# Convolution taps spread over ScalarE and GpSimd, and one reduce for the absolute maximum, in the last stage of an 8-core layer kernel

## The chip, the cores and the metric

The kernel runs on the 8 cores of one Trainium2 chip. The metric is device time in microseconds (us), from the start of the program to its end on the slowest core; lower is better. Each core works on its own half of one of the four sequences (2048 of 4096 rows), with no traffic between cores.

## The reference

One layer: a gated recurrent block with a post-norm, then a feed-forward block with quantized linear layers. Only the second half is touched by the change. Cut to what matters:

```python
def act_quant(x):                      # one scale for each row of x
    scale = 127.0 / clip(max(abs(x), axis=-1), 1e-5)
    return clip(round(x * scale), -128, 127) / scale
def bit_linear(x, w): ...              # act_quant(x) times ternary w
h = bit_linear(x, w1)                  # 1024 -> 4096 channels
h = depthwise_conv1d(h, conv_w, conv_b)   # 3 taps along time, for each channel
h = silu(h)
y = bit_linear(h, w2)                  # 4096 -> 1024: needs the row's max(abs(h)) first
x = layernorm(x + y)
```

The second `bit_linear` can start on a row only when the absolute maximum over all its 4096 channels is known.

## The kernel before

It is written by hand: each engine has its own function with its instructions in a fixed order, and counters (semaphores) between them. **Stage B** (up to about 660 us) is the recurrent block in split bf16, with the quantization of the weights beside it. **Stage C** (`pe_stage_c`, `dve_stage_c`, `act_stage_c`, `pool_stage_c`) is the feed-forward block. Its 2048 rows are cut in 8 groups (`NG`) of 256 time positions (`GW`); a group's 4096 channels are 32 chunks of 128 partitions, and a **step** `i` handles two chunks. So a group has 16 steps (`NP`), there are 128 steps with work on the first layer, and `p` is the step's place in its group. In step `i`:

- TensorE (`pe_m1`) computes two chunks of the first layer into `ps_m1[i % 2]`: 16 matmuls of 258 columns.
- VectorE (`dve_evict`) scales them into `hpre[i % 2]`, two chunks of 258 columns with the neighbours that the convolution needs. It may overwrite a buffer only when all taps of step `i - 2` have read it.
- ScalarE (`act_tap`) makes the centre tap with the bias, one instruction for each chunk, into `sc_a[i % 2]`.
- VectorE (`dve_conv`, called for step `i - 1`) adds the left taps (L1107) and the right taps (L1115), two instructions each.
- ScalarE (`act_silu`, step `i - 1`) applies silu into `hact` (L1451), a ring of 24 slots of two chunks, and makes the absolute values `habs` (L1455).
- VectorE (`dve_max`, step `i - 2`) keeps a running maximum `rmax2` of `habs` (L1170) and folds it into `rmax` at the end of the group (L1176).

When a group `q` has its maximum, TensorE transposes it (L843, at step `MXP` = 4 of the next group), VectorE reduces it and makes the scales (`dve_mx`, one step later), and TensorE spreads them over partitions into `ps_s` (L821). Then VectorE quantizes the group's `hact` in eight pieces (`dve_quant`, L1153, at the steps in `QUANT_AT`), ScalarE casts each to bf16 (`act_cast`, L1462), and from step 10 of that group on TensorE runs the second layer beside the first (`pe_m2`, L769): eight matmuls of 512 columns in each step, so that 128 rows of output (`tn`, two in a group) take eight steps. VectorE takes each finished half of 512 columns out of `ps_o` and adds the residual (`dve_o_half`, L1187); the matmuls that overwrite that half wait for it (`o_ev`). The layer norm of the output rows is done by ScalarE (`act_o_square`, `act_o_norm`) and by small operations of GpSimd (`pool_stage_c`), which otherwise has no work in this stage.

Three last tiles of the first half of the layer (the "ladder": `dve_tile`, `act_tile`, `pool_tile`) run in the first 33 steps of stage C.

The order on VectorE in a step is what the loop of `dve_stage_c` says: mx, quant, evict, taps, max, output half, ladder.

Of the kernel before, what the change touches and what calls it, by code (L numbers as in the profile page):

```python
# [49 lines left out]
MXP = 4  # L50
# [4 lines left out]
NSTEP = M2_STEP + NP * NG + 3  # L55
# [96 lines left out]
def build_nc():  # L152
# [653 lines left out]
    def pe_stage_c(pe):  # L806
# [6 lines left out]
        for i in range(M2_STEP + NP * NG + 1):  # L813
            L, p = divmod(i, NP)
            q, u = L - 1, i - M2_STEP
            if p == MXP + 1 and 0 <= q < NG:
# [8 lines left out]
            if L < NG:  # L825
                pe_m1(pe, L, p)
# [272 lines left out]
    def dve_conv(v, n):  # L1099
        p = n % NP  # L1100
        for i in range(2):
            m = 2 * p + i
            k = 2 * n + i
# [14 lines left out]
    def dve_evict(v, L, p):  # L1118
# [13 lines left out]
    def dve_mx(v, q):  # L1132
# [3 lines left out]
        v.tensor_reduce(ac[:, 0:2], ps_t[:, 0:GW].rearrange("p (c t) -> p c t", c=2),  # L1136
                        AX, OP.max).then_inc(mx_v, 1)
# [21 lines left out]
    def dve_max(v, L, p):  # L1159
        n = NP * L + p  # L1160
        v.wait_ge(h_abs, n + 1)
        c = (NP + 1) * L + p
        if p == 0:
            if L >= 1:
                v.wait_ge(h_max, c)
            v.tensor_scalar(rmax2[:], habs[n % 2][:], 1e-5, None, OP.max
                            ).then_inc(h_max, 1)
        else:
            v.wait_ge(h_max, c)
            v.tensor_tensor(rmax2[:], rmax2[:], habs[n % 2][:], op=OP.max  # L1170
                            ).then_inc(h_max, 1)
# [19 lines left out]
    def dve_stage_c(v):  # L1191
# [8 lines left out]
        for i in range(NSTEP):  # L1200
            L, p = divmod(i, NP)
            q = L - 1
            if p == MXP + 1 and 0 <= q < NG:
                dve_mx(v, q)
            if p in QUANT_AT and 0 <= q < NG:
                dve_quant(v, q, QUANT_AT[p])
            if i < NP * NG:
                dve_evict(v, L, p)
            if 1 <= i <= NP * NG:
                dve_conv(v, i - 1)  # L1210
            if 2 <= i <= NP * NG + 1:
                dve_max(v, *divmod(i - 2, NP))

# [219 lines left out]
    def act_tap(a, n):  # L1433
# [4 lines left out]
        for i in range(2):  # L1438
# [310 lines left out]
```

## Time and profile before

| | |
|---|---|
| median of 3 runs | 1220.99 us (1220.83 to 1223.44) |
| the profiled execution: span of its slowest core (core 7) | 1220.9 us |
| spans of the other seven cores | 1210.8 to 1219.5 us |
| TensorE busy, whole span | 1103.6 us (90%) |
| VectorE busy | 811.3 us (66%) |
| ScalarE busy | 792.7 us (65%) |
| GpSimd busy | 229.5 us (19%) |

The span runs from the first to the last instruction of a core, and the shares are shares of the span. The rows below are of core 7, the slowest. In a timeline the first number is the start in us from the start of the span, the second how long the group of instructions ran. Instructions on one engine overlap by some 0.07 to 0.1 us when one follows the other directly, so what an instruction takes from an engine's time is the distance from one start to the next. Names of buffers have no number in the rows: `ps_m` is `ps_m1[0]` or `ps_m1[1]`.

### The profile page before, as it was taken

What the parts mean: (1) busy time and instruction counts of PE and PEld (TensorE: products, weight loads), DVE (VectorE), ACT (ScalarE), POOL (GpSimd) and SP (SyncE); (2) the same over time, 40 slices, a digit from 0 to 9 for tenths busy, and PEclk for the clock granted to TensorE, in tenths of its full rate; (3) what the DMA queues carried; (4) which work ended last, traced back from release to release, by engine and by line L of the source; (5) the groups of instructions that cost most, each with busy time, mean ns of one, the idle gap of its engine ahead of it and who ended that gap; (6) DMA issues with size and microseconds to landing.
All of it is one profiled execution on the core that took longest, in us unless ns stands there. A gap on an engine that the chain in (4) does not pass through costs nothing.

```text
span 1220.9 us, 26330 instructions; the slowest of 8 cores (1210.8 to 1220.9 us)
## 1 busy us (share of the span) xinstructions
PE 1103.6 (90%) x8622; PEld 846.2 (69%) x8622; DVE 811.3 (66%) x1502; ACT 792.7 (65%) x1248; POOL 229.5 (19%) x375
## 2 busy tenths in 40 slices
PE   5978999999999899899999665889999999999986
PEld 4457888988888788888887444556565656565633
DVE  4227554342526547466653998989898989898950
ACT  4147548586754747558463876978686878787842
POOL 0024012011212535354341111000000000000011
PEclk9899999999999999999999987999999999999999
DMA  8578768777653866776659210212021211210101
GB/s 249 174 224 271 227 186 249 211 242 244 211 182 89 238 186 203 245 227 230 170 193 259 83 53 28 53 36 61 36 61 36 60 37 43 55 35 36 35 35 69
DMA packets 85302, 169.74 MB, mean 139 GB/s; under 512 B 31796, under 2 KB 48855, under 8 KB 85168
## 3 DMA queue, kind: packets, MB, share of 16 engines
q1 hardware_dynamic: 77520, 146.60, 40.1%
q10 hardware_dynamic: 7648, 21.47, 5.1%
q8 instruction: 70, 1.15, 0.4%
q14 instruction: 64, 0.52, 0.1%
HBM read 138.41 MB, written 29.64 MB: 138 GB/s over the span
## 4 chain that ended last, share of the span: by engine, by line
PE 56%; DVE 15%; issue 13%; ACT 8%; DMA 3%; DVEq 1%; SPq 1%; POOL 1%; ACTq 1%; POOLq 0%
PE ps_a L714 10%; PE ps_a L715 10%; PE ps_a L716 10%; PE ps_o L769 8%; PE ps_m L788 7%; DVE hpre L1126 3%; DVE sc_a L1107 3%; DVE rmax L1170 2%; DVE sc_a L1115 2%; DMA stream<-w1t_f 2%; PE ps_a L684 2%; PE ps_a L686 2%; PE ps_a L685 2%; ACT sc_a L1440 1%; PE ps_tr L591 1%
## 5 line engine op out<-in xcount | busy, mean ns | idle before, releaser
L788 PE MATMUL ps_m<-r1qg,w1q 128*128 128x258 bf16 x2048 | 255.7, 280 | 27.9 <-DVE hpre L1126 27.9
L788 PEld LDWEIGHTS ps_m<-r1qg,w1q 128*128 128x128 fp8e4 x2048 | 202.5, 100 | 82.2 <-issue 34.3
L769 PE MATMUL ps_o<-w2q,hq_b 128*128 128x512 fp8e4 x1024 | 242.4, 381 | 13.7 <-DVE o_t L1187 10.6
L769 PEld LDWEIGHTS ps_o<-w2q,hq_b 128*128 128x128 bf16 x1024 | 98.5, 98 | 121.3 <-issue 27.7
L1440 ACT ACTIVATE sc_a<-hpre,s_convb,s_cw 128x256 f32<-128x256 f32 x256 | 139.0, 590 | 59.4 <-DVE hpre L1126 56.3
L714 PE MATMUL ps_a<-X_hi,Wout_hi 128*128 128x256 bf16 (+1 forms) x448 | 123.5, 276 | 12.4 <-DVE X_lo L1081 12.4
L715 PE MATMUL ps_a<-X_lo,Wout_hi 128*128 128x256 bf16 (+1 forms) x448 | 123.6, 276 | 0.0
L716 PE MATMUL ps_a<-X_hi,Wout_lo 128*128 128x256 bf16 (+1 forms) x448 | 123.2, 275 | 0.0
L715 PE MATMUL ps_a<-X_lo,Win_hi 128*128 128x256 bf16 (+1 forms) x448 | 122.0, 272 | 0.0
L715 PE MATMUL ps_a<-pB_l,WD_hi 128*128 128x256 bf16 (+1 forms) x448 | 122.0, 272 | 0.0
L714 PE MATMUL ps_a<-pB_h,WD_hi 128*128 128x256 bf16 (+1 forms) x448 | 122.0, 272 | 0.0
L714 PE MATMUL ps_a<-X_hi,Win_hi 128*128 128x256 bf16 (+1 forms) x448 | 121.9, 272 | 0.0
L716 PE MATMUL ps_a<-X_hi,Win_lo 128*128 128x256 bf16 (+1 forms) x448 | 121.7, 272 | 0.0
L716 PE MATMUL ps_a<-pB_h,WD_lo 128*128 128x256 bf16 (+1 forms) x448 | 121.6, 272 | 0.0
L1107 DVE SCALAR_TENSOR_TENSOR sc_a<-hpre,s_cw,sc_a 128x256 f32<-128x256 f32 x256 | 115.4, 490 | 0.8 <-ACT sc_a L1440 0.8
L1115 DVE SCALAR_TENSOR_TENSOR sc_a<-hpre,s_cw,sc_a 128x256 f32<-128x256 f32 x256 | 111.7, 476 | 0.3
L1088 DVE SCALAR_TENSOR_TENSOR zS<-ps_a,s_boutc,zS 128x256 f32<-128x256 f32 (+1 forms) x64 | 30.3, 483 | 114.9 <-PE ps_a L716 105.6
L1126 DVE SCALAR_TENSOR_TENSOR hpre<-ps_m,dqs 128x516 f32<-128x516 f32 x128 | 88.0, 688 | 23.6 <-PE ps_m L788 22.8
L1451 ACT ACTIVATE hact<-sc_a 128x512 f32<-128x512 f32 x128 | 79.9, 625 | 35.4 <-DVE sc_a L1115 34.4
L1455 ACT ACTIVATE habs<-hact 128x512 f32<-128x512 f32 x128 | 80.6, 630 | 19.5 <-ACT hact L1451 1.3
L1588 POOL CAST tb<-tk 128x1024 fp8e4<-128x1024 int16 x64 | 74.5, 1164 | 98.3 <-DVE tk L1031 68.7
L1153 DVE SCALAR_TENSOR_TENSOR hq_i<-hact,ps_s 128x1024 int16<-128x1024 f32 x64 | 77.4, 1213 | 10.5 <-PE ps_s L821 9.3
(173 smaller groups left out, 2071.2 us busy)
## 6 DMA issues: line engine op xcount, KB each, us to landing
stream<-w1t_f SPq DMA_DIRECT2D x64, 512.0 KB, 7.1
stream<-w2t_f SPq DMA_DIRECT2D x64, 512.0 KB, 5.4
stream<-xo_fm SPq DMA_DIRECT2D x16, 520.0 KB, 6.6
stream<-xq_fm SPq DMA_DIRECT2D x16, 520.0 KB, 4.8
xtm<-x_tm ACTq DMA_DIRECT2D x16, 512.0 KB
r_hbm<-ab ACTq DMA_DIRECT2D x16, 512.0 KB
o_t<-r_hbm SPq DMA_DIRECT2D x16, 512.0 KB, 3.3
out_tm<-o_t SPq DMA_DIRECT2D x16, 512.0 KB, 2.6
```

The source lines that it names most:

```text
L714: pe.matmul(od, W_hi[ph][:, wc:wc + 128], mh, start=(k == 0), stop=False)
L715: pe.matmul(od, W_hi[ph][:, wc:wc + 128], ml, start=False, stop=False)
L716: mm = pe.matmul(od, W_lo[ph][:, wc:wc + 128], mh, start=False, stop=(k == 7 and ph != 1))
L769: mm = pe.matmul(ps_o[:, nh * 512:(nh + 1) * 512], hq_b[g % 2][:, c * GW + si * 128:c * GW + si * 128 + 128], w2q[:, c * H + nh * 512:c * ...
L788: mm = pe.matmul(ps_m1[n % 2][:, i * 512:i * 512 + HW], w1q[:, c * DH + m * 128:c * DH + m * 128 + 128], r1qg[L % 2][:, c * RQW + 1:c * RQ ...
L1107: v.scalar_tensor_tensor(sa, h[:, 0:GW], s_cw[:, m:m + 1], sa, OP.mult, OP.add).then_inc(conv_c, 1)
L1115: v.scalar_tensor_tensor(sa, h[:, 2:2 + GW], s_cw[:, 64 + m:65 + m], sa, OP.mult, OP.add).then_inc(conv_d, 1)
L1126: v.scalar_tensor_tensor(hpre[n % 2][:].rearrange("p (c t) -> p c t", c=2), ps_m1[n % 2][:].rearrange("p (c t) -> p c t", c=2)[:, :, 0:HW] ...
L1153: v.scalar_tensor_tensor(hq_i[J % 2][:].rearrange("p (c t) -> p c t", c=4), hact[:, c0:c0 + 1024].rearrange("p (c t) -> p c t", c=4), 1.0, ...
L1440: a.activation(sc_a[n % 2][:, i * GW:(i + 1) * GW], hpre[n % 2][:, i * HW + 1:i * HW + 1 + GW], AF.Identity, bias=s_convb[:, m:m + 1], sca ...
L1451: a.activation(hact[:, c0:c0 + 2 * GW], sc_a[n % 2][:], AF.Silu).then_inc(conv_s, 1)
L1455: a.activation(habs[n % 2][:], hact[:, c0:c0 + 2 * GW], AF.Abs).then_inc(h_abs, 1)
```

## The change

The left taps go from VectorE to ScalarE: after the centre taps of step `n`, `act_tap` multiplies the left columns of `hpre` by their weight into a buffer `t_left`, of which there is one. GpSimd adds `t_left` to `sc_a` in one instruction of 512 columns (`pool_conv`), and VectorE adds the right taps only. The pass that made absolute values and its buffers are gone. In place of a running maximum in every step, every fourth step VectorE reduces the last eight chunks in the ring by one instruction that takes absolute values on the way (`dve_max`); it reads one column of all eight chunks, which lie 256 words apart, and then the next column. At the group's end one more instruction joins the four partial results to two, TensorE transposes four blocks in place of two, and `dve_mx` reduces over both. The transposes come one step earlier (`MXP` = 3), and the spreading of the scales behind the first layer's matmuls of its step, no longer ahead of them. On VectorE the order in a step becomes: evict, mx, max, quant, output half, ladder, taps. GpSimd's loop now goes by steps too: the sum first, then the small operations of the norm and of the ladder; the last pass of the norm on ScalarE is a step later.

```diff
-MXP = 4
+MXP = 3
...
     def pe_stage_c(pe):
...
+            if L < NG:
+                pe_m1(pe, L, p)
-            if p == MXP + 1 and 0 <= q < NG:
+            if p == MXP + 2 and 0 <= q < NG:
                 pe.wait_ge(mx_v, 3 * q + 2)
...
-            if L < NG:
-                pe_m1(pe, L, p)
...
             if p == MXP and 0 <= q < NG:
-                pe.wait_ge(h_max, (NP + 1) * (q + 1))
+                pe.wait_ge(h_max, 5 * (q + 1))
...
-                for si in range(2):
-                    tr = pe.transpose(ps_t[:, si * 128:(si + 1) * 128],
-                                      rmax[:, si * 128:(si + 1) * 128], s_idf[:])
+                for b in range(4):
+                    tr = pe.transpose(ps_t[:, b * 128:(b + 1) * 128],
+                                      rmax2[:, b * 128:(b + 1) * 128], s_idf[:])
...
     def dve_conv(v, n):
         p = n % NP
+        v.wait_ge(conv_c, n + 1)
         for i in range(2):
...
-            v.wait_ge(conv_a, k + 1)
-            v.scalar_tensor_tensor(sa, h[:, 0:GW], s_cw[:, m:m + 1], sa, OP.mult, OP.add
-                                   ).then_inc(conv_c, 1)
...
-            v.wait_ge(conv_c, k + 1)
             v.scalar_tensor_tensor(sa, h[:, 2:2 + GW], s_cw[:, 64 + m:65 + m], sa, OP.mult,
                                    OP.add).then_inc(conv_d, 1)
...
+    def dve_max(v, L, b):
+        n = NP * L + 4 * b + 3
+        c0 = ((n - 3) % (RING // 2)) * 2 * GW
+        r = rmax4[:, b * GW:(b + 1) * GW]
+        v.wait_ge(conv_s, n + 1)
+        if b == 0 and L >= 1:
+            v.wait_ge(mx_tr, L)
+            v.wait_ge(h_max, 5 * L)
+        v.tensor_reduce(r, hact[:, c0:c0 + 8 * GW].rearrange("p (c t) -> p t c", c=8), AX,
+                        OP.max, apply_absolute_value=True).then_inc(h_max, 1)
+        if b == 3:
+            v.wait_ge(h_max, 5 * L + 4)
+            v.scalar_tensor_tensor(rmax2[:], rmax4[:, 0:2 * GW], 1e-5,
+                                   rmax4[:, 2 * GW:4 * GW], OP.max, OP.max
+                                   ).then_inc(h_max, 1)
...
     def dve_stage_c(v):
...
+            if i < NP * NG:
+                dve_evict(v, L, p)
             if p == MXP + 1 and 0 <= q < NG:
                 dve_mx(v, q)
+            if i - 2 in range(3, NP * NG, 4):
+                dve_max(v, *divmod((i - 2) // 4, 4))
             if p in QUANT_AT and 0 <= q < NG:
                 dve_quant(v, q, QUANT_AT[p])
-            if i < NP * NG:
-                dve_evict(v, L, p)
-            if 1 <= i <= NP * NG:
-                dve_conv(v, i - 1)
-            if 2 <= i <= NP * NG + 1:
-                dve_max(v, *divmod(i - 2, NP))
-
             for nh in range(2):
...
             if i < LADDER_STEPS:
                 dve_tile(v, NSLOT + i)
+            if 1 <= i <= NP * NG:
+                dve_conv(v, i - 1)
...
     def act_tap(a, n):
...
+        if n >= 1:
+            a.wait_ge(conv_c, n)
+        for i in range(2):
+            m = 2 * p + i
+            a.activation(t_left[0][:, i * GW:(i + 1) * GW],
+                         hpre[n % 2][:, i * HW:i * HW + GW], AF.Copy,
+                         scale=s_cw[:, m:m + 1]).then_inc(conv_l, 1)
...
     def act_silu(a, n):
...
         a.activation(hact[:, c0:c0 + 2 * GW], sc_a[n % 2][:], AF.Silu).then_inc(conv_s, 1)
-        a.wait_ge(conv_s, n + 1)
-        if n >= 2:
-            a.wait_ge(h_max, (NP + 1) * ((n - 2) // NP) + (n - 2) % NP + 1)
-        a.activation(habs[n % 2][:], hact[:, c0:c0 + 2 * GW], AF.Abs).then_inc(h_abs, 1)
...
+    def pool_conv(gp, n):
+
+        gp.wait_ge(conv_l, 2 * n + 2)
+        gp.wait_ge(conv_a, 2 * n + 2)
+        gp.tensor_tensor(sc_a[n % 2][:], sc_a[n % 2][:], t_left[0][:], op=OP.add
+                         ).then_inc(conv_c, 1)
...
     def pool_stage_c(gp):
...
+        for i in range(NSTEP):
+            if i < NP * NG:
+                pool_conv(gp, i)
...
+            if i < LADDER_STEPS:
+                pool_tile(gp, NSLOT + i)
```

What this moves, at the two places on which the prediction rests. First VectorE, in step `p` = 9 of a group in the middle. Before (`hpre` is the evict, `sc_a` the taps, `rmax` the running maximum, `hq_i` the quant, `o_t` the output half):

```order
L1153 SCALAR_TENSOR_TENSOR hq_i_135<-hact,ps_s 128x1024
L1126 SCALAR_TENSOR_TENSOR hpre_125<-ps_m_1,dqs_137 128x516
L1107 SCALAR_TENSOR_TENSOR sc_a_126<-hpre_124,s_cw,sc_a_126 128x256 x2
L1115 SCALAR_TENSOR_TENSOR sc_a_126<-hpre_124,s_cw,sc_a_126 128x256 x2
L1170 TENSOR_TENSOR rmax_130<-rmax_130,habs_129 128x512
L1187 SCALAR_TENSOR_TENSOR o_t_139,tcl_55<-ps_o,acol_53,o_t_139 128x512
```

The same step in the changed kernel:

```order
L1118 SCALAR_TENSOR_TENSOR hpre_125<-ps_m_1,dqs_136 128x516
L1160 TENSOR_REDUCE rmax_129<-hact 128x256
L1146 SCALAR_TENSOR_TENSOR hq_i_134<-hact,ps_s 128x1024
L1176 SCALAR_TENSOR_TENSOR o_t_138,tcl_55<-ps_o,acol_53,o_t_138 128x512
L1106 SCALAR_TENSOR_TENSOR sc_a_126<-hpre_124,s_cw,sc_a_126 128x256 x2
```

The evict is now first, the taps (one pair) last, and between them stand the reduce over eight chunks, the quant and the output half.

Second TensorE, around the transposes of the maximum. Before (`ps_m` is the first layer, `ps_o` the second, `ps_t` the transposes, `ps_s` the spreading of the scales):

```order
L788 MATMUL ps_m_0<-r1qg_122,w1q 128x258 x16
L769 MATMUL ps_o<-w2q,hq_b_132 128x512 x8
L843 MATMUL ps_t<-s_idf,rmax 128x128 x2
L821 MATMUL ps_s<-s_idf,acol_53 128x128 x2
L788 MATMUL ps_m_1<-r1qg_122,w1q 128x258 x16
```

In the changed kernel:

```order
L769 MATMUL ps_o<-w2q,hq_b_131 128x512 x8
L843 MATMUL ps_t<-s_idf,rmax_128 128x128 x4
L788 MATMUL ps_m_0<-r1qg_122,w1q 128x258 x16
L769 MATMUL ps_o<-w2q,hq_b_131 128x512 x8
L788 MATMUL ps_m_1<-r1qg_122,w1q 128x258 x16
L823 MATMUL ps_s<-s_idf,acol_53 128x128 x2
```

Between the transposes and the `ps_s` matmuls there was nothing; now a step and the next step's first-layer matmuls lie between them.

## Rows read from the trace of the kernel before

**Rows 1.** Busy time by stretch: the three parts of stage C, core 7.
```profile
660.60:757.81 97.21, 60.84 (x472) 47.23 (x471) 87.58 (x170) 69.44 (x113) 12.43 (x25) 0.88 0.26 78
757.81:1157.11 399.30, 373.19 (x2516) 247.03 (x2517) 372.35 (x749) 313.09 (x512) 34.03 (x91) 0.99 0.15 44
1157.11:1220.92 63.81, 49.35 (x228) 21.81 (x225) 23.67 (x43) 24.41 (x31) 6.99 (x28) 0.97 0.16 58
```
Columns: stretch, its length, then busy us (x instructions) of PE, PEld, DVE, ACT, POOL; TensorE's granted clock, DMA share, GB/s.

**Rows 2.** Timeline of TensorE over one group; in brackets the idle time before.
```profile
1017.92 1.93 PE L788 MATMUL ps_m<-r1qg,w1q 128*128 128x258 bf16 x16
...
1025.15 1.94 PE L788 MATMUL ps_m<-r1qg,w1q 128*128 128x258 bf16 x16
...
1028.65 1.94 PE L788 MATMUL ps_m<-r1qg,w1q 128*128 128x258 bf16 x16
...
1056.75 0.68 PE L821 MATMUL ps_s<-s_idf,acol 128*128 128x128 f32 x4 [2.32 <-DVE acol L1142]
...
1079.58 1.93 PE L788 MATMUL ps_m<-r1qg,w1q 128*128 128x258 bf16 x16
```

**Rows 3.** Waits, 780 to 1165 us: waiter, releaser, total us, times, longest.
```profile
ACT hact L1451 <- DVE sc_a L1115: 28.5, 61, 0.8
...
PE ps_s L821 <- DVE acol L1142: 14.0, 6, 2.4
PE ps_o L769 <- DVE o_t L1187: 8.1, 19, 1.2
```

**Rows 4.** Timeline of VectorE in the same group.
```profile
1019.03 0.74 DVE L1187 SCALAR_TENSOR_TENSOR o_t<-ps_o,acol,o_t 128x512 f32<-128x512 f32 x1
...
1020.84 0.69 DVE L1126 SCALAR_TENSOR_TENSOR hpre<-ps_m,dqs 128x516 f32<-128x516 f32 x1
1021.44 0.87 DVE L1107 SCALAR_TENSOR_TENSOR sc_a<-hpre,s_cw,sc_a 128x256 f32<-128x256 f32 x2
...
1023.02 0.68 DVE L1170 TENSOR_TENSOR rmax<-rmax,habs 128x512 f32<-128x512 f32 x1
1023.63 1.21 DVE L1153 SCALAR_TENSOR_TENSOR hq_i<-hact,ps_s 128x1024 int16<-128x1024 f32 x1
```

**Rows 5.** Timeline of ScalarE in the same group.
```profile
1030.10 1.23 ACT L1474 ACTIVATE o_t<-o_t,tcl 128x1024 f32<-128x1024 f32 x1
1031.23 1.08 ACT L1440 ACTIVATE sc_a<-hpre,s_convb,s_cw 128x256 f32<-128x256 f32 x2
1032.22 0.61 ACT L1451 ACTIVATE hact<-sc_a 128x512 f32<-128x512 f32 x1
1032.98 0.63 ACT L1455 ACTIVATE habs<-hact 128x512 f32<-128x512 f32 x1
1033.52 1.07 ACT L1440 ACTIVATE sc_a<-hpre,s_convb,s_cw 128x256 f32<-128x256 f32 x2
```

**Rows 6.** Groups by line, whole span: ScalarE with one per-partition scale and no bias.
```profile
L1404 ACT ACTIVATE stream<-stream,trec 128x1024 f32<-128x1024 f32 x64 | 72.4, 1136 | 7.4 <-DMA stream<-w1t_f 5.8 <-ACT ab L1351 1.5
```

**Rows 7.** Groups by line: GpSimd's sum in stage B, VectorE's reduce of contiguous words.
```profile
L1527 POOL TENSOR_TENSOR xtm<-xtm,s_betb 128x1024 f32<-128x1024 f32 x16 | 37.7, 2358 | 45.5 <-DMA xtm<-x_tm 45.5
...
L1016 DVE TENSOR_REDUCE lc<-ab 128x1 f32<-128x1024 f32 x16 | 19.4, 1213 | 0.9 <-ACT ab L1344 0.9
```

**Rows 8.** Timeline where GpSimd's sum meets VectorE's taps.
```profile
692.34 2.36 POOL L1527 TENSOR_TENSOR xtm<-xtm,s_betb 128x1024 f32<-128x1024 f32 x1
...
692.57 2.81 DVE L1107 SCALAR_TENSOR_TENSOR sc_a<-hpre,s_cw,sc_a 128x256 f32<-128x256 f32 x2
```

**Rows 9.** Timeline of TensorE just after a wait for the scales, another group.
```profile
993.94 2.84 PE L788 MATMUL ps_m<-r1qg,w1q 128*128 128x258 bf16 x16
```

**Rows 10.** Timeline of TensorE after the last first-layer matmul.
```profile
1163.83 1.89 PE L769 MATMUL ps_o<-w2q,hq_b 128*128 128x512 fp8e4 x8 [2.04 <-ACT hq_b L1462]
1167.26 4.48 PE L769 MATMUL ps_o<-w2q,hq_b 128*128 128x512 fp8e4 x20 [1.54 <-DVE o_t L1187]
...
1173.28 0.68 PE L821 MATMUL ps_s<-s_idf,acol 128*128 128x128 f32 x4 [1.33 <-DVE acol L1142]
```

More of the change, by code:

```diff
@@ L54 @@
 M2_STEP = NP + M2P
-NSTEP = M2_STEP + NP * NG + 3
+NSTEP = M2_STEP + NP * NG + 4
 RQW = 384
@@ L368, in build_nc @@
     conv_a = sem("conv_a")
+    conv_l = sem("conv_l")
     conv_c = sem("conv_c")
@@ L1573, in pool_tile, with pool_unit @@
                              op=OP.mult).then_inc(lad_g, 1)
+    def pool_unit(gp, slot):
+        u = tern_at(slot - 1)
+        if u and u[0] == "t2":
+            k = (u[1] - 1) * NU + u[2]
+            wait_used(gp, *u)
+            if k >= 4:
+                gp.wait_ge(tb_st[k % 4], 16 * (k // 4))
+            gp.tensor_copy(tb[k % 4][:], tk[k % 2][:], saturate=False
+                           ).then_inc(t2_cast, 1)
     def pool_stage_b(gp):
@@ L1579, in pool_stage_b @@
         gp.wait_ge(c_late, 16 * NLATE)
-        for slot in range(LOOP_SLOT, NSLOT + LADDER_STEPS):
+        for slot in range(LOOP_SLOT, NSLOT):
             pool_tile(gp, slot)
-            u = tern_at(slot - 1)
-            if u and u[0] == "t2":
-                k = (u[1] - 1) * NU + u[2]
-                wait_used(gp, *u)
-                if k >= 4:
-                    gp.wait_ge(tb_st[k % 4], 16 * (k // 4))
-                gp.tensor_copy(tb[k % 4][:], tk[k % 2][:], saturate=False
-                               ).then_inc(t2_cast, 1)
@@ new lines, in pool_stage_b, with pool_o_mean @@
+            pool_unit(gp, slot)
+    def pool_conv(gp, n):
[3 more added lines that the diff above has]
+                         ).then_inc(conv_c, 1)
+    def pool_o_mean(gp, tn):
+        c, b = tcl[tn % 2], OC * tn
+        gp.wait_ge(o_ev, 2 * tn + 2)
+        if tn >= 2:
+            gp.wait_ge(o_nrm, tn - 1)
+        gp.tensor_tensor(c[:, 3:4], c[:, 0:1], c[:, 1:2], op=OP.add).then_inc(o_col, 1)
+        gp.wait_ge(o_col, b + 1)
+        gp.tensor_scalar(c[:, 4:5], c[:, 3:4], -1.0 / H, None, OP.mult
+                         ).then_inc(o_col, 1)
+        gp.wait_ge(o_col, b + 2)
+        gp.tensor_tensor(c[:, 5:6], c[:, 4:5], c[:, 4:5], op=OP.mult).then_inc(o_col, 1)
@@ new lines, in pool_o_scale @@
+    def pool_o_scale(gp, tn):
+        c, b = tcl[tn % 2], OC * tn
+        gp.wait_ge(o_sq, tn + 1)
+        gp.tensor_scalar(c[:, 6:7], c[:, 2:3], 1.0 / H, EPS, OP.mult, OP.add
+                         ).then_inc(o_col, 1)
+        gp.wait_ge(o_col, b + 4)
+        gp.tensor_tensor(c[:, 7:8], c[:, 6:7], c[:, 5:6], op=OP.subtract
+                         ).then_inc(o_col, 1)
+        gp.wait_ge(o_col, b + 5)
+        gp.tensor_tensor(c[:, 8:9], c[:, 7:8], s_mhalf[:], op=OP.pow).then_inc(o_col, 1)
+        gp.wait_ge(o_col, b + 6)
+        gp.tensor_tensor(c[:, 9:10], c[:, 4:5], c[:, 8:9], op=OP.mult
+                         ).then_inc(o_col, 1)
@@ new lines, in pool_stage_c @@
+    def pool_stage_c(gp):
+        gp.wait_ge(t2_cast, 2 * NU)
+        for i in range(4):
+            gp.wait_ge(tb_st[i], 16 * 2 * NU // 4)
+        gp.wait_ge(cw_v, 1)
+        for i in range(NSTEP):
+            if i < NP * NG:
+                pool_conv(gp, i)
+            tn, r = divmod(i - M2_STEP - 9, 8)
+            if r == 0 and 0 <= tn < 2 * NG:
+                pool_o_mean(gp, tn)
+            tn, r = divmod(i - M2_STEP - 10, 8)
+            if r == 0 and 0 <= tn < 2 * NG:
+                pool_o_scale(gp, tn)
+            if i < LADDER_STEPS:
+                pool_tile(gp, NSLOT + i)
```

63 lines of the change are left out of this document (9 added, 54 removed).

## The prediction

> **What bounds the kernel now.** I read the busy time by stretch first. Stage C has three parts [rows 1]. In the first, 97.2 us for 26 steps, VectorE is busy for 87.6 and TensorE for 60.8: VectorE sets the pace, at 3.7 us a step. In the second, 399.3 us with both layers in every step, TensorE is busy for 373.2 and VectorE for 372.4, so either could be the bound; which one it is, the timeline tells. TensorE starts first-layer matmuls at 1025.15 and 1028.65 [rows 2], 3.50 us apart and with no idle time noted: 16 matmuls of 258 columns and 8 of 512, back to back. A group is 61.66 us (1017.92 to 1079.58), 16 steps are 56.0, so 5.7 us go to small matmuls and waits. The table of waits names them [rows 3]: six times, once in a group, 14.0 us in total for the scales (`ps_s` after `acol`; 2.32 us in this group [rows 2]), and 8.1 us in 19 waits for VectorE to take out an output half. So in the second stretch TensorE is the bound, VectorE is just behind it, and all that can be won is those waits: 26.1 us of idle time (399.3 less 373.2). The third stretch is the drain after the last first-layer matmul.
>
> **What the engines get.** An instruction costs its engine the distance to the next start. VectorE [rows 4]: evict 0.60, left and right taps 1.58 together, running maximum 0.61, quant 1.13 (1.21 less 0.08), output half 0.67. That is 2.79 in every step, 44.6 in a group, and with eight quants (9.0), four halves (2.7), mx and fold (2.0) 58.3 us. ScalarE [rows 5]: centre taps 0.99, silu 0.76 (it waits for its own result before the Abs), Abs 0.54, an output pass 1.13.
>
> - *Left taps to ScalarE.* The pair of centre taps, with two per-partition operands, takes 0.99. With one such operand fewer 1024 columns take 1.136 [rows 6] and not 1.23 [rows 5], so I take 0.09 off each: 0.82 for the pair. Abs goes (0.54) and silu becomes 0.53, since nothing waits for it on its own engine. A step is 0.99 + 0.82 + 0.53 = 2.34 where it was 2.29. With casts (8 of 0.95), output passes and the scale row, 12.2 together, a group takes ScalarE 49.6 us. That lies beside TensorE's 58, if the order lets it.
> - *Sum to GpSimd.* 1024 columns take 2.36 [rows 7]. For 512 it is at least half of that, 1.18, and at most all of it; I take 1.3, as it should go mostly by length. GpSimd has no other work but the norm's small operations: hidden, but in the path from evict to silu.
> - *Maximum.* Four running maxima (2.4 in all) become one reduce over 2048 words. Contiguous words take 1.213 for 1024 [rows 7], and twice that less one start is **2.2**; this is my value, and it supposes that words 256 apart are read like neighbours. No row shows such a read. Below 2.2 nothing points. As the upper end I take the 2.30 ns a word of the GpSimd sum, a streaming instruction with two inputs [rows 7]: 4.7.
> - *VectorE in sum.* 16 x (0.60 + 0.79) + 4 x 2.2 + 9.0 + 2.7 + 2.4 = 45 us in a group, from 58.
>
> **First stretch.** TensorE is not the bound, so the path counts. A step's evict (0.65 with its signal), four taps (1.9), the sum (1.4) and the right taps (0.9) must be over before the evict two steps on: 4.9 for two steps, 2.45 each, so 64 for 26. ScalarE's other work comes on top: 13.9 for the ladder, 3.8 for four casts, 1.3 for a table load. Start: 2.9. VectorE now does its right taps last, so a reduce stands between evict and taps; of its 2.2 some 1.0 would have been waiting for the sum, and six times 1.2 is 7. The quants beside two of them and the ladder's instructions add some 5. Twice GpSimd's sum of 1024 columns for the ladder holds up taps, which the trace shows: while it ran, two taps took 2.81 and not 0.87 [rows 8]. 2 x 1.2 = 2.4. All in all 100, against 97.2: **+3**. VectorE's relief is no gain here, since its path through two more engines is as long as its own work was. Were all these delays hidden by one another, it would be 83 (-14 at most); I hold to +3 with -5 and +8 around it.
>
> **Second stretch.** Step by step, with T the end of a step's first-layer matmuls:
> - *The wait for the scales goes.* Transposes end in step 3, mx is done in step 4 (evict 0.65 + 1.5 us of mx), and `ps_s` comes 3.5 us after that step's T. **-14.0** [rows 3]. The two transposes more are 0.2 each: +0.4 in six groups, +2.3.
> - *Slower matmuls after it.* Behind three of those waits 16 matmuls took 2.84 and not 1.93 [rows 9], and the next eight lost as much; the granted clock of the stretch is 0.99 [rows 1]. If TensorE does not stop there, I expect this to go: **-4.8**.
> - *The wait for the output half grows.* In steps 1 and 9 the half is due at T + 4.36: 1.73 of the second layer, 1.77 of the first, 0.86 up to the first matmul that overwrites it. In step 9 VectorE needs 0.7 + 2.2 + 1.13 + 0.75 = 4.8, and ScalarE, held up by the heavy steps before, makes it later by some 0.4: 0.8. In step 1 it is 0.7 + 2.2 + 0.17 + 0.6 (join) + 0.75 = 4.4, and the join reads two inputs in SBUF while GpSimd sums, so it may wait as in [rows 8], some 0.5 more: 0.9 with a rest of the signal. 1.7 in a group, 11 in 6.3 groups, against 8.1: **+3**.
> - *The first 16 steps* no longer wait for VectorE's backlog at four places: **-2**.
>
> Together -15.5: a group of about 59.7 to 60.3 us.
>
> **Drain.** The three waits of 2.04, 1.54 and 1.33 [rows 10] become one: cast and scales are in time, but the last reduce now stands ahead of the output half, for about 3.1 us. With the transposes: **-1.4**.
>
> **The sum.** +3 - 15.5 - 1.4 = -13.9. The profiled execution's span is 1220.9 us, and the median of the runs 1220.99, so they can be taken as the same: **1207 us**.
>
> **The rivals.**
>
> *Reading words 256 apart is slow (slower than before).* If such a word costs the mean of the two ends, 1.74 ns, the reduce takes 3.5 us. Every reduce sits ahead of the output half. In step 1 the half is then ready at T + 5.8, in step 9 at T + 6.1. Worse, in step 5 the taps come at T + 5.3 only, ScalarE waits with silu and starts the next taps late; worked on, step 7's sum reaches VectorE after the evict of step 8, and step 9 starts 1.5 late: about 3.5 us of wait in each of the two steps and a group of 65. That is +5 in 6.3 groups, or 31, and in the first stretch six times 1.3 less what overlaps, 5: 1207 + 36 = **1243**. The break-even: these come to some 27 us for each us of the reduce, so 14 us are used up at 2.7. For it: no row has such a read. Against it: VectorE's words come one by one in every row here, whatever their operation, and the write side is an eighth. The Trainium skill, Vector Engine (DVE) Microarchitecture Reference, § Measured stream behaviour on trn2, says that a port keeps its rate only for runs of two adjacent words or more, and gives 1.73 ns a column where one source hops at every word; by that the reduce takes an estimated 3.5 us and the change loses. It also reports one single-source operation that alternated between two regions at the full rate, so that it isn't certain here. No row of this trace decides between them.
>
> *The silus wait (no change).* Even now ScalarE waits 61 times for taps, 28.5 us [rows 3], some 0.5 each. If it does so in each step behind the longer path, and the left taps cost as much as the centre ones, a group takes ScalarE 16 x (2.5 + 0.54) + 12.2 = 61 and more, what TensorE has now: 1207 + 2 x 6.3 = **1220**. Against it: TensorE's 3.5 leave 1.05 over the path's 2.45.
>
> *Everything is hidden better than I hold.* The first stretch at its lower end, and the output halves no later than now: 1207 - 5 - 3 - 2 = **1197**. The order shows that the change does what it says: no Abs, one reduce in four steps.
>
> **How the numbers follow.** Forecast 0.47 (with 1199 to 1215 as its own range), the slow read 0.34, the waiting silus 0.13, better hiding 0.06. About 0.2%, 2.4 us, can be told from no change here. Faster: 0.47 + 0.06 and a few hundredths for waiting silus below 1218.5, less as much for a reduce between 2.2 and 2.7: 0.53. Slower: 0.34 and half of the silus' case, 0.39. Same: 0.08. The range leaves out the lowest cases and the slower part of the second: 1197 to 1245.
>
> **What would show it.** Right: the reduce takes 2.2 to 2.3 us; no wait of TensorE for `acol`; a group at 59.5 to 60.5; waits for `o_t` about 11 us; the first stretch at 100; GpSimd's sum 1.2 to 1.4. Wrong: a reduce over 2.7 us, with waits for `o_t` of 3 us; ScalarE waiting over 10 us a group for taps; a sum of 2 us or more, which lengthens the path to 2.8 a step; taps of over 1.5 us in most steps, which would mean that GpSimd and VectorE meet each time.

## The result, and the profile after

The changed kernel takes 1292.4 us (median of four runs, 1289.3 to 1293.6) where the kernel before takes 1221.8; the ratio is 1.0571, with a 95% interval of 1.0551 to 1.0591. It is slower by 71 us. (Some executions run with a lower granted clock on four of the eight cores and take longer; times and ratios here leave them out.) The profiled execution has a span of 1291.2 us on its slowest core, core 7; the other cores are within 12 us of it, so the loss is on all cores.

First the busy time by stretch, cut where the first first-layer matmuls start, where the second layer starts, and where the last first-layer matmuls start (before, cut in the same way at 660.60, 759.58 and 1155.34: 99.0, 395.8 and 65.6 us; the columns are those of [rows 1]):

```profile
core 7: us, PE busy (x) PEld busy (x) DVE busy (x) ACT busy (x) POOL busy (x), PEclk, DMA share, GB/s
661.49:772.25 110.76, 67.89 (x490) 52.40 (x489) 83.30 (x109) 75.60 (x140) 45.90 (x50) 0.86 0.23 70
772.25:1220.82 448.57, 388.97 (x2497) 255.55 (x2497) 334.77 (x459) 324.26 (x607) 152.03 (x193) 0.93 0.13 38
1220.82:1291.20 70.38, 53.29 (x245) 24.02 (x243) 27.80 (x42) 26.13 (x35) 9.71 (x31) 0.91 0.17 60
```

So +11.8, +52.8 and +4.8 us. VectorE is relieved, as planned (75% of the second stretch, where it was 93%), yet TensorE is idle for 59.6 us of it (448.57 less 388.97), and its busy time has grown too: its granted clock is 0.93, where [rows 1] have 0.99.

The groups by line say what the new operations cost:

```profile
L1590 POOL TENSOR_TENSOR sc_a<-sc_a,t_left 128x512 f32<-128x512 f32 x128 | 164.5, 1285 | 370.4 <-ACT t_left L1436 370.4
...
L1106 DVE SCALAR_TENSOR_TENSOR sc_a<-hpre,s_cw,sc_a 128x256 f32<-128x256 f32 x256 | 123.1, 522 | 43.7 <-POOL sc_a L1590 43.6
L1160 DVE TENSOR_REDUCE rmax<-hact 128x256 f32<-128x2048 f32 x32 | 118.0, 3687 | 13.0 <-ACT hact L1447 12.0 <-issue 0.2
L1436 ACT ACTIVATE t_left<-hpre,s_cw 128x256 f32<-128x256 f32 x256 | 114.2, 493 | 0.0
```

The reduce takes 3.69 us. The waits from 780 to 1165 us answer to [rows 3]:

```profile
ACT hact L1447 <- DVE sc_a L1106: 77.8, 32, 4.3
...
DVE hpre L1118 <- PE ps_m L788: 46.6, 26, 3.7
PE ps_o L769 <- DVE o_t L1176: 42.1, 10, 5.0
DVE sc_a L1106 <- POOL sc_a L1590: 31.5, 23, 3.0
```

TensorE's wait for `acol` is gone from this stretch, as intended. But its wait for the output half has grown from 8.1 us to 42.1, in ten waits instead of nineteen: two in each group. The timelines of VectorE, TensorE and ScalarE at one of them, step 9:

```profile
1057.77 0.70 DVE L1118 SCALAR_TENSOR_TENSOR hpre<-ps_m,dqs 128x516 f32<-128x516 f32 x1
1058.59 3.65 DVE L1160 TENSOR_REDUCE rmax<-hact 128x256 f32<-128x2048 f32 x1
1062.17 1.21 DVE L1146 SCALAR_TENSOR_TENSOR hq_i<-hact,ps_s 128x1024 int16<-128x1024 f32 x1
1063.30 0.74 DVE L1176 SCALAR_TENSOR_TENSOR o_t<-ps_o,acol,o_t 128x512 f32<-128x512 f32 x1
...
1063.96 0.87 DVE L1106 SCALAR_TENSOR_TENSOR sc_a<-hpre,s_cw,sc_a 128x256 f32<-128x256 f32 x2
```

```profile
1053.20 1.94 PE L788 MATMUL ps_m<-r1qg,w1q 128*128 128x258 bf16 x16
...
1064.19 1.87 PE L769 MATMUL ps_o<-w2q,hq_b 128*128 128x512 fp8e4 x4 [4.69 <-DVE o_t L1176]
1065.85 1.28 PE L801 MATMUL ps_t<-s_idf,dqcols 128*128 128x127 f32 x6
1066.99 2.14 PE L788 MATMUL ps_m<-r1qg,w1q 128*128 128x258 bf16 x16
```

```profile
1065.04 0.63 ACT L1447 ACTIVATE hact<-sc_a 128x512 f32<-128x512 f32 x1 [3.82 <-DVE sc_a L1106]
```

Behind evict (0.70), reduce (3.65) and quant (1.21) stand the output half, for which TensorE waits 4.69 us, and the right taps, for which ScalarE's silu waits 3.82. And the four matmuls after the wait take 1.87 us where four take 1.02 in the kernel before:

```profile
1045.63 1.02 PE L769 MATMUL ps_o<-w2q,hq_b 128*128 128x512 fp8e4 x4 [0.18 <-DVE o_t L1187]
```

The granted clock is 0.50 over the slow four (1064.19 to 1065.85) and 1.00 over the others: they run at the lower of the engine's two clock levels (1.2 instead of 2.4 GHz). The wait in step 1 is 3.65 us. Both come back in every group, and behind each of the ten some matmuls are slow.

### The profile page after: what moved, and what is told of

Read it like the earlier page. It is cut to its first block, busy times and chain, and to the rows that moved or that the text cites. A ratio compares the mean times of both kernels' runs of the same rounds, so it can differ in the third digit from the quotient of the medians.

```text
span 1291.2 us, 25927 instructions; the slowest of 8 cores (1279.9 to 1291.2 us)
## 1 busy us (share of the span) xinstructions
PE 1132.8 (88%) x8638; PEld 863.0 (67%) x8638; DVE 775.4 (60%) x1150; ACT 812.1 (63%) x1376; POOL 382.0 (30%) x503
## 4 chain that ended last, share of the span: by engine, by line
PE 56%; ACT 15%; issue 14%; DVE 9%; POOL 2%; DMA 1%; SPq 1%; ACTq 1%; DVEq 0%; POOLq 0%
PE ps_a L714 10%; PE ps_a L715 10%; PE ps_a L716 10%; PE ps_o L769 7%; PE ps_m L788 6%; ACT sc_a L1428 4%; ACT t_left L1436 4%; DVE sc_a L1106 3%; DVE rmax L1160 2%; ACT hact L1447 2%; POOL sc_a L1590 2%; PE ps_a L684 1%; PE ps_a L685 1%; PE ps_a L686 1%; DVE hq_i L1146 1%
## 5 line engine op out<-in xcount | busy, mean ns | idle before, releaser
L788 PE MATMUL ps_m<-r1qg,w1q 128*128 128x258 bf16 x2048 | 272.2, 291 | 41.0 <-DVE hpre L1118 41.0
L769 PE MATMUL ps_o<-w2q,hq_b 128*128 128x512 fp8e4 x1024 | 252.9, 391 | 61.8 <-DVE o_t L1176 56.3
L788 PEld LDWEIGHTS ps_m<-r1qg,w1q 128*128 128x128 fp8e4 x2048 | 212.2, 104 | 103.5 <-issue 48.2
L1590 POOL TENSOR_TENSOR sc_a<-sc_a,t_left 128x512 f32<-128x512 f32 x128 | 164.5, 1285 | 370.4 <-ACT t_left L1436 370.4
L1106 DVE SCALAR_TENSOR_TENSOR sc_a<-hpre,s_cw,sc_a 128x256 f32<-128x256 f32 x256 | 123.1, 522 | 43.7 <-POOL sc_a L1590 43.6
L1160 DVE TENSOR_REDUCE rmax<-hact 128x256 f32<-128x2048 f32 x32 | 118.0, 3687 | 13.0 <-ACT hact L1447 12.0
L1436 ACT ACTIVATE t_left<-hpre,s_cw 128x256 f32<-128x256 f32 x256 | 114.2, 493 | 0.0
```

Of the source, the lines that this page charges most:

```text
L769: mm = pe.matmul(ps_o[:, nh * 512:(nh + 1) * 512], hq_b[g % 2][:, c * GW + si * 128:c * GW + si * 128 + 128], w2q[:, c * H + nh * 512:c * ...
L788: mm = pe.matmul(ps_m1[n % 2][:, i * 512:i * 512 + HW], w1q[:, c * DH + m * 128:c * DH + m * 128 + 128], r1qg[L % 2][:, c * RQW + 1:c * RQ ...
L1106: v.scalar_tensor_tensor(sa, h[:, 2:2 + GW], s_cw[:, 64 + m:65 + m], sa, OP.mult, OP.add).then_inc(conv_d, 1)
L1160: v.tensor_reduce(r, hact[:, c0:c0 + 8 * GW].rearrange("p (c t) -> p t c", c=8), AX, OP.max, apply_absolute_value=True).then_inc(h_max, 1)
L1436: a.activation(t_left[0][:, i * GW:(i + 1) * GW], hpre[n % 2][:, i * HW:i * HW + GW], AF.Copy, scale=s_cw[:, m:m + 1]).then_inc(conv_l, 1)
L1590: gp.tensor_tensor(sc_a[n % 2][:], sc_a[n % 2][:], t_left[0][:], op=OP.add).then_inc(conv_c, 1)
```

## The experiments

**The hop.** The prediction took 2.2 us for the reduce on the supposition that words 256 apart are read like neighbours. The first experiment takes the maximum over eight neighbouring words instead (so over the wrong ones), with nothing else changed:

```
-  hact[...].rearrange("p (c t) -> p t c", c=8)
+  hact[...].rearrange("p (t c) -> p t c", c=8)
```

> The changed kernel with the same reduce over the same 2048 words, but the eight words of one result are neighbours (the maximum is then over the wrong words; everything else stays). Theory (the hop of 256 words costs): the reduce takes 2.2 to 2.3 us and not 3.69, TensorE's waits for the output half fall from 3.65 and 4.7 to 1 us or less, the granted clock of the second stretch comes back to 0.97 or more, and the time is 1205 to 1220. Rival (the place of the reduce ahead of the output half, and the longer path through ScalarE and GpSimd, cost whatever its length): 1250 or more. Rival (the absolute-value flag costs): the reduce stays at 3.7 and the time at 1292.

Measured: 1237.2 us, ratio 1.0145 (1.0122 to 1.0168), between what theory (1205 to 1220) and rival (1250 or more) gave. By groups and by stretch:

```profile
L1160 DVE TENSOR_REDUCE rmax<-hact 128x256 f32<-128x2048 f32 x32 | 73.1, 2284 | 15.2 <-ACT hact L1447 14.3 <-issue 0.2
```

```profile
659.75:767.89 108.14, 67.24 (x489) 51.78 (x488) 81.03 (x109) 75.60 (x140) 45.58 (x50) 0.86 0.24 71
767.89:1166.55 398.66, 369.71 (x2496) 247.08 (x2497) 302.11 (x460) 324.50 (x607) 153.91 (x193) 0.98 0.14 43
1166.55:1234.40 67.85, 52.90 (x245) 24.00 (x243) 25.75 (x41) 26.12 (x35) 10.76 (x31) 0.94 0.17 63
```

The hop costs 1.40 us a reduce (3687 less 2284 ns) and 55 of the 71 us. Of the 49.9 us that it costs in the second stretch, 19.3 are TensorE's busy time (388.97 less 369.71, for the same matmuls) and 30.6 its idle time. But the kernel is still 16 us slower than before, so the hop is not all of it.

**The flag.** The strided reduce without the absolute value (`apply_absolute_value` left out; a plain maximum):

> The changed kernel with the absolute value left out of the reduce (plain maximum over words 256 apart). Hop theory: the reduce stays at 3.6 to 3.7 us, and the time at 1285 to 1297. Rival (the flag costs): 2.2 to 2.5 us and a time near that of the reduce over neighbours.

The reduce took 3689 ns and the kernel 1290.1 us (one execution): the flag is free.

**Which hop.** The same 2048 words, the read alternating between two chunks (`"p (b c t) -> p b t c", b=4, c=2`, 1024 results, so the maximum isn't folded to the end):

> The changed kernel with the reduce over the same 2048 words, but over two chunks at a time (the read alternates between two words 256 apart, then steps on; 1024 results instead of 256, so the maximum is not folded over all chunks). Theory (each read that isn't next to the one before is slow): 3.6 to 3.8 us, as for eight chunks. Rival (two alternating places are read at the full rate): 2.2 to 2.4 us, and a time near 1237.

```profile
L1161 DVE TENSOR_REDUCE rmax<-hact 128x1024 f32<-128x2048 f32 x32 | 74.4, 2325 | 16.5 <-ACT hact L1448 16.1 <-issue 0.2
```

2.33 us, and 1235.8 us in the one run. The theory falls, the rival is right: two alternating places are read at the full rate, eight are not.

**A correct version without the hop.** The two chunks of a step are interleaved, so the reduce reads runs of two neighbours (code shortened):

```
-  activation(hact[c0:c0+512], sc_a, Silu)
+  activation(hact[c0:c0+512].rearrange("p (t c) -> p c t", c=2),
+             sc_a.rearrange("p (c t) -> p c t", c=2), Silu)
-  .rearrange("p (c t) -> p t c", c=8), AX
+  .rearrange("p (k t c) -> p t k c", k=4, c=2), XY
```

The quant becomes two instructions of 512 that read every second word.

> The changed kernel with the two chunks of a step interleaved word by word: silu writes every second word, the reduce reads runs of two neighbours and hops between four steps, the quant reads every second word, in two instructions of 512. The result is the reference's. Theory: runs of two words are read at the full rate, so the reduce takes 2.2 to 2.3 us; words two apart (8 bytes) cost nothing to write or read, silu stays at 0.53 to 0.6, two quants take 1.2 to 1.25 together; time 1207 to 1222. Rival (every step that isn't to the next word costs): quants of 2 us together, silu of 0.8, and a time of 1240 or more.

1237.7 us, 1.0150 (1.0133 to 1.0168): the reduce took 2284 ns, the two halves of a quant about 1.28 us in place of 1.21, silu 669 ns in place of 622. The rates are as expected, and the time is that of the reduce over neighbours, above the expected 1207 to 1222.

**The place on VectorE.** First with the strided reduce, output half and right taps ahead of reduce and quant:

> The changed kernel with VectorE's order turned: output half and right taps ahead of the reduce and the quant, in every step. The reduce stays at 3.69 us. Theory (the reduce costs because it stands ahead of what TensorE and ScalarE wait for): TensorE's waits for the output half almost go (under 1 us each), ScalarE's waits for taps fall from 93.6 to under 50 us; but the evict behind reduce and quant is late by 0.5 to 1.5 us, so the time is 1215 to 1245. Rival (VectorE's longer work is the cost, wherever it stands): 1270 or more.

1274.4 us, 1.0449 (1.0424 to 1.0474): better by 18, but the number is the rival's (1270 or more). What the theory said of the waits came in part: from 780 to 1165 us ScalarE's wait for taps fell from 77.8 to 4.5 us, TensorE's for the output half only from 42.1 to 33.8. VectorE's timeline shows why:

```profile
1042.24 3.69 DVE L1160 TENSOR_REDUCE rmax<-hact 128x256 f32<-128x2048 f32 x1
1045.85 1.21 DVE L1146 SCALAR_TENSOR_TENSOR hq_i<-hact,ps_s 128x1024 int16<-128x1024 f32 x1
1046.98 0.69 DVE L1118 SCALAR_TENSOR_TENSOR hpre<-ps_m,dqs 128x516 f32<-128x516 f32 x1
1047.58 0.74 DVE L1176 SCALAR_TENSOR_TENSOR o_t<-ps_o,acol,o_t 128x512 f32<-128x512 f32 x1
```

The half of step 9 is now in time, but an output tile has two halves, a step apart, and the second (1047.58) stands behind the reduce of the step before it: TensorE waited 3.42 us for that one. ScalarE waited 37.8 us for quants, with its taps queued behind.

With the interleaved layout, and the reduce last of all (behind the quant too):

> The interleaved version (reduce 2.28 us) with VectorE's order turned: evict, mx, right taps, output half, quant, and the reduce last. Theory: of its 2.1 us waits for the output half, which stood at steps 1 and 9 of each group, under 0.5 each is left; the quant is no longer behind the reduce, so ScalarE's cast comes in time (what went wrong in the kernel with the reduce ahead of the quant); group 57.5 to 59.5 us, time 1205 to 1220. Rival (the evict behind the late reduce, and the longer path in the first stretch, keep the time): 1230 or more.

1226.3 us, 1.0040 (1.0026 to 1.0054): between theory (1205 to 1220) and rival (1230 or more). Two waits are left in a group, 0.75 and 2.27 us, both for the second half of a tile.

**The scales alone.** The kernel before, with this part of the change and no other:

```
-MXP = 4
+MXP = 3
-  PE: ps_s ahead of the first-layer matmuls of step MXP + 1
+  PE: ps_s behind those of step MXP + 2
-  VectorE: mx, quant, evict
+  VectorE: evict, mx, quant
```

> The kernel before with one part of the change alone: transposes of the maximum a step earlier, the scales' matmuls behind the first-layer matmuls of step 5, and on VectorE the evict ahead of mx and quant. Taps, sum, Abs and running maximum stay as before. Theory: the six waits for acol (14.0 us) and the slow matmuls behind them (4.8) go, the halves wait some 0.5 us more in steps with a quant, and the time is 1200 to 1212. Rival (the quant now behind the evict makes the output half and the taps late, and what is won in one wait is lost in another, as in the change itself): 1216 to 1226.

1202.3 us, 0.9852 (0.9837 to 0.9867). One group of it, one of the reduce over neighbours, and one of the change, each from `ps_s` to `ps_s`:

```profile
1038.37:1098.42 60.05, 57.89 (x399) 38.65 (x398) 57.80 (x118) 47.95 (x79) 4.69 (x14) 1.00 0.11 36
```

```profile
1005.29:1067.13 61.84, 57.79 (x401) 39.03 (x400) 47.70 (x73) 50.67 (x96) 24.12 (x31) 1.00 0.17 48
```

```profile
1040.53:1110.06 69.53, 60.99 (x400) 40.37 (x399) 52.53 (x73) 50.56 (x96) 23.72 (x31) 0.95 0.15 43
```

The length less TensorE's busy time is its idle time: 60.05 - 57.89 = 2.2 us with the scales alone, 61.84 - 57.79 = 4.1 with a reduce over neighbours, 69.53 - 60.99 = 8.5 in the change, whose matmuls also take 3.2 us more. And VectorE: it is busy for 57.80 us in the fastest of the three, and for 47.70 in a slower one. Its busy time was not what counted.

**The taps alone.** The change, with the maximum as before (Abs, four running maxima of 512):

> The changed kernel with the maximum as before (Abs by ScalarE, four running maxima of 512 by VectorE); the taps' and the sum's move and the new order of the scales stay. It prices the move of the taps without any long reduce. VectorE is at 47 us a group, ScalarE at 16 x 3.1 + 12.2 = 62. Theory (the path evict, taps, sum, taps, silu is not a bound by itself, but ScalarE is now): first stretch and start of the second 5 us or more above before, group at 62 to 64, time 1225 to 1245. Rival (the long reduce was the whole loss): under 1222.

1317.9 us, 1.0795 (1.0780 to 1.0809), slower than the change itself and far past what was expected. The waits from 780 to 1165 us:

```profile
DVE rmax L1164 <- ACT habs L1455: 97.2, 73, 2.8
ACT hact L1451 <- DVE sc_a L1108: 55.6, 37, 2.6
PE ps_o L771 <- DVE o_t L1181: 42.2, 15, 6.7
```

VectorE waits for the Abs with its right taps queued behind, and ScalarE's silu waits for those taps with the next Abs behind it: two engines that work in order wait for each other in turn. ScalarE was busy for only 315 of the 385 us, so it was not the bound that was forecast. (In the change the reduce waits for silu in four steps of 16 only, 7.7 us here.)

**The reduce alone.** The scales' order and the strided reduce, all taps on VectorE as before:

> The kernel before with the new order of the scales and the strided reduce (no Abs), but taps all on VectorE as before. VectorE then has 16 x (0.60 + 1.58) + 4 x 3.6 + 9 + 2.7 + 2.4 = 63.4 us in a group. Theory (the reduce's hop is the loss, whoever does the taps): 1275 to 1310. Rival (the loss needs the longer path over GpSimd): 1245 or less.

1289.3 us, 1.0560 (1.0546 to 1.0574): with no GpSimd in the path the loss is the same. (VectorE's order differs too: the reduce stands behind the taps here, and ahead of the output half as in the change.) The same again with the interleaved layout:

> The kernel with the new order of the scales, no Abs, the interleaved layout (reduce 2.28 us), and all taps on VectorE as before: it differs from the interleaved version of the change (1237.7) only in who does left taps and sum, and in VectorE's order. VectorE is at 58 us a group. Theory (the move of the taps costs by itself, through the longer path in the first stretch): 1205 to 1222, its first stretch as long as before's (97 to 99 us). Rival (the taps' move is neutral, and what is left over is the reduce of 2.28 us ahead of the output half): 1232 or more.

1238.0 us, 1.0134 (1.0108 to 1.0159), so the rival is right: moving the taps changed nothing in the time, 1237.7 against 1238.0. (The two kernels differ in VectorE's order too.) By stretch it did: the first stretch is 94.7 us here and 108.6 with the taps moved, the second 413.4 and 401.3. In this kernel TensorE's waits are 2.08 and 3.20 us a group:

```profile
988.52 1.02 PE L768 MATMUL ps_o<-w2q,hq_b 128*128 128x512 fp8e4 x4 [2.08 <-DVE o_t L1184]
...
1020.98 1.32 PE L768 MATMUL ps_o<-w2q,hq_b 128*128 128x512 fp8e4 x4 [3.20 <-DVE o_t L1184]
```

**A version that beats both.** The scales' order alone, and VectorE's output half right behind the evict:

```
-  evict, mx, quant, taps, maximum, output half
+  evict, output half, mx, quant, taps, maximum
```

> The kernel with the new order of the scales alone (1202.3), and VectorE's output half moved right behind the evict. Its waits for the output half were 15.4 us in the second stretch (0.4 to 1.24 each). Theory: the half is then ready at least 1.6 us earlier, the waits fall under 4 us, and the time is 1190 to 1197. Rival (VectorE, at 58 us of 60, only moves its lateness to the evict or the taps): 1200 to 1206.

1193.4 us, 0.9768 (0.9751 to 0.9785): 28 us faster than before, 99 faster than the change. From 780 to 1165 us TensorE's waits for the output half are down to 1.9 us, from 15.4 with the scales' order alone. The larger waits of the table beside it, and the second stretch:

```profile
DVE o_t L1187 <- PE ps_o L769: 9.1, 7, 4.8
PE ps_o L769 <- ACT hq_b L1461: 6.7, 7, 2.2
...
PE ps_o L769 <- DVE o_t L1187: 1.9, 4, 0.8
```

```profile
752.97:1123.00 370.03, 362.53 (x2487) 242.49 (x2486) 364.29 (x738) 304.17 (x503) 36.63 (x91) 1.00 0.16 46
```

VectorE is busy for 98% of the stretch and TensorE too, and neither waits for the other for long. The same place for the half, with the interleaved layout and the reduce of 2.28 us:

> The version with interleaved layout, no Abs and all taps on VectorE, and the output half right behind the evict. Theory: the reduce no longer stands ahead of what TensorE waits for; the waits for the half fall under 4 us; time 1190 to 1200, like the same move without the reduce. Rival (the reduce of 2.28 us makes evicts late by itself): 1203 or more.

1216.4 us, 0.9960 (0.9943 to 0.9977): the rival is right. 23 us lie between the two, though the reduce does the work of four running maxima and an Abs. From 780 to 1165 us TensorE waited 23.2 us for output halves, in fourteen waits, of which all but the last two are for a second half. At one of them:

```profile
1007.29 2.28 DVE L1168 TENSOR_REDUCE rmax<-hact 128x256 f32<-128x2048 f32 x1
1009.48 0.69 DVE L1125 SCALAR_TENSOR_TENSOR hpre<-ps_m,dqs 128x516 f32<-128x516 f32 x1
1010.08 0.74 DVE L1184 SCALAR_TENSOR_TENSOR o_t<-ps_o,acol,o_t 128x512 f32<-128x512 f32 x1
```

```profile
1010.98 1.89 PE L768 MATMUL ps_o<-w2q,hq_b 128*128 128x512 fp8e4 x8 [1.54 <-DVE o_t L1184]
```

The reduce closes a step, and evict and half of the next step stand behind it. This evict starts 4.1 us after the matmuls that it reads have ended (1005.36). In the kernel without the reduce the evict ahead of a second half starts 1.9 us after (963.37 against 961.44), and that half is in time to within 0.1 us. So the long instruction delays the evict, as the rival had it, and the half with it.

## Why the prediction was wrong

The reduce that reads words 256 apart took 3.69 us and not 2.2, and this is the step of the prediction that failed first. The sum at a reduce of 2.2 us was 30 us too low besides, above all in the waits for the output halves. These kernels lead from before to after:

| kernel | us | step |
|---|---|---|
| before | 1221 | |
| the scales' order | 1202 | -19 |
| and the reduce for Abs and running maxima, full-rate read | 1238 | +36 |
| and the hop of 256 words | 1289 | +51 |
| and left taps and sum moved (the change) | 1292 | +3 |

The steps are not pure, and their prices hold in this order only. The third brings the join, two more transposes, quants in two pieces and a slower silu with the reduce, and the last changes VectorE's order too. With Abs and the running maxima kept, moving taps and sum costs 116 us (1202 to 1318).

- *The scales.* The mechanism is right: TensorE no longer waits for them in the second stretch, and its granted clock there is 1.00. That the size is right is partly luck. Forecast were -14.0 and -4.8, 18.8 together, and alone the part gives -18.8 (by medians, 1221.1 to 1202.3). But both terms belong to the second stretch, and that fell by 14.6 (395.8 to 381.2 us): TensorE's busy time by 6.5, while its waits for the output half grew from 8.1 to 15.4. Another 4.0 came from the first stretch (99.0 to 95.0), where one wait for the scales fell from 9.1 to 3.4, which the prediction had not counted. It also read the trace a little too evenly: behind the three slow groups of 16 matmuls (2.77, 2.95 and 2.84 us) the next eight took 2.77, 1.89 and 2.70 us, where 1.89 is full speed, so they were slow in two cases and not in all three.
- *Costs of the small operations.* Right: the sum 1.285 us (1.3 taken), the pair of left taps 0.80 (0.82), and the reduce over neighbours 2.28 (2.2).
- *The reduce of the kernel itself.* This is the step that failed: "it supposes that words 256 apart are read like neighbours". They are not: 3.69 us. The rival "reading words 256 apart is slow" had 3.5 us, from the mean of two ends, and is what happened. The Trainium skill's 1.73 ns a column for one source that hops at every word (Vector Engine (DVE) Microarchitecture Reference, § Measured stream behaviour on trn2) gives an estimated 3.5 us as well, and the trace agrees within 5% (3687 ns over 2048 words is 1.80 a word). The full rates that this section of the Trainium skill reports for runs of two words and for a single source alternating between two regions are both seen here, at 2284 and 2325 ns. The exception was held against the rule in the prediction; it holds for two places, not for eight, and with no row for the other side the slow read deserved more than 0.34.
- *The price of it.* The rival's 1243 was too low by 49. 30 of these lie in the sum from which it starts (next point). Its idle time was about right: 31 us were forecast for the second stretch and 30.6 came, with waits of 3.65 and 4.7 us where it had 3.5 in steps 1 and 9. (In step 9 the evict starts at 1057.77, 2.6 us after the matmuls that it reads, which end at 1055.14, and not 1.5.) Left out was that TensorE runs slow matmuls behind such waits: 19.3 us of busy time in the second stretch, 0.93 of clock against 0.98. [Rows 9] had shown that behind a wait of 2.32 us, and the prediction counted it as a gain from the scales, and not as a cost of the new waits. Forecast were 27 us for each us of reduce; measured 55 over 1.40, 39.
- *The sum at a reduce of 2.2.* Also wrong, though the reduce took what was said: 1237 and not 1207. By stretches, +9.2 (forecast +3), +2.9 (forecast -15.5), +2.3 (forecast -1.4), against the 99.0, 395.8 and 65.6 of before.
- *The output halves* are the largest part of that. TensorE's waits for them grew from 8.1 to 24.6 us (780 to 1165 us), +16.5 where +3 was forecast. That is 13.5 of the 18.4 us by which the forecast for the second stretch was off. Another 2.5 are TensorE's busy time: it was to fall by 4.8 and rise by 2.3 for the transposes, and it is 369.7 us as before, since some matmuls behind the new waits are slow as well. In a group, forecast were waits of 0.8 in step 9 and 0.9 in step 1; in the kernel with the reduce over neighbours they were 1.98 and 2.08. For step 9, its TensorE and VectorE timelines:

```profile
1017.96 1.94 PE L788 MATMUL ps_m<-r1qg,w1q 128*128 128x258 bf16 x16
...
1026.24 1.02 PE L769 MATMUL ps_o<-w2q,hq_b 128*128 128x512 fp8e4 x4 [1.98 <-DVE o_t L1176]
```

```profile
1017.22 0.88 DVE L1106 SCALAR_TENSOR_TENSOR sc_a<-hpre,s_cw,sc_a 128x256 f32<-128x256 f32 x2 [3.03 <-POOL sc_a L1590]
...
1021.18 0.70 DVE L1118 SCALAR_TENSOR_TENSOR hpre<-ps_m,dqs 128x516 f32<-128x516 f32 x1
1022.01 2.29 DVE L1160 TENSOR_REDUCE rmax<-hact 128x256 f32<-128x2048 f32 x1
1024.21 1.21 DVE L1146 SCALAR_TENSOR_TENSOR hq_i<-hact,ps_s 128x1024 int16<-128x1024 f32 x1
1025.34 0.75 DVE L1176 SCALAR_TENSOR_TENSOR o_t<-ps_o,acol,o_t 128x512 f32<-128x512 f32 x1
...
1054.74 1.50 DVE L1164 SCALAR_TENSOR_TENSOR rmax<-rmax 128x512 f32<-128x512 f32 x1
```

  The matmuls end at 1019.9, and the evict comes at 1021.18, 1.3 us late and not 0.4: two steps earlier the taps waited 3.03 us for the sum, since ScalarE had a cast and an output pass to do first. The path through ScalarE and GpSimd has no slack in steps with a reduce. In step 1 (last row, later in the trace) the join takes 1.50 us, where it takes 0.69 in the kernel with the reduce last. It meets GpSimd's sum, as the taps do in [rows 8]:

```profile
1054.43 1.26 POOL L1590 TENSOR_TENSOR sc_a<-sc_a,t_left 128x512 f32<-128x512 f32 x1 [1.24 <-ACT t_left L1436]
```

  The traces show it for every join. In this kernel the six of eight that start within a sum take 1.50 to 1.65 us. Of the other two, one meets no sum and takes 0.69; the other starts 0.24 us ahead of a sum and takes 0.69 as well, but that sum takes 1.58 and not 1.27. In the kernel with the reduce last no join meets a sum, and all eight take 0.69. The prediction had named this, at 0.5 us; it is 0.8.
- *The drain.* Forecast was one wait of 3.1 us, with the casts in time. In the kernel with the reduce over neighbours TensorE waited 0.95 and 1.36 us for casts and 3.80 for the output half, and its busy time was 1.8 us longer.
- *The first stretch.* It grew by 9.2 us with the reduce over neighbours and by 11.8 in the change. With the taps on VectorE it is 94.7 with the same reduce. So the longer path costs 14 us there. The 2.45 us a step came from a chain of durations, which leaves out what ScalarE and VectorE do between the links; what of that counted most was not taken apart. The forecast of +3 had -5 to +8 around it.
- *The relief of VectorE* was forecast as 13 us a group, and 10.1 came (57.80 to 47.70). It was right to say that busy time is no gain by itself. But the running maxima of four steps became one long instruction in one step, and the kernel with all of VectorE's work back and no long instruction is the fastest.

What stays open is how the 23 us between the last two kernels of the experiments divide. The rows there show the long reduce ahead of a late evict and a late half, but the long reduce, the quant in two pieces and the slower silu were not tried apart.

## What to carry to other kernels

Where engines work in order and hand over once a step, cost an instruction by what is queued behind it in its own step and in the next, not by its share of the busy time: a reduce of 2.3 us in place of four maxima of 0.6, with what came along with it, lost 36 us here, and still 23 with the output half moved ahead. Put first on each engine what the bounding engine waits for. If a change bundles several edits, measure each alone: this one held a gain of 19 us under a loss of 90.

## What the runs showed of the hardware

- A reduce over eight chunks, word by word, takes 1.80 ns a word, over neighbours, pairs or two alternating chunks 1.12 to 1.14 (2284 and 2325 ns for 2048 words). The absolute value costs nothing (3689 against 3687 ns).
- A silu of 512 words that writes every second word takes 669 ns against 622, and a quant that reads every second word of 512 takes 679 ns, near the 696 of the evict of 516.
- In the second stretch of the change all ten waits of TensorE of 3.64 to 5.04 us for an output half were followed, at once or within the next 20 matmuls, by some at the lower clock. Behind waits of 2.0 to 2.35 us it was so only in some cases: four matmuls after 2.08 us took 1.02 us at 995.22 in the kernel with the reduce over neighbours, and 16 after 2.32 us took 2.84 in [rows 9].
- VectorE's join of two SBUF inputs takes 0.69 us alone and 1.50 when it starts within GpSimd's sum; where the sum started second, the sum took 1.58 us in place of 1.27.
